# Turning the outputs of a pair of heads with four 128x128 transposes in place of four products with a picking matrix

**Profile.** The page is one execution under the profiler, slowest core; times in us unless marked ns, Lnnn a source line. Parts: engine busy times, 40 slices in busy tenths (PEclk is TensorE's granted clock), DMA queues, the critical chain, the costliest instruction groups (busy, mean ns, idle before and its releaser), DMA issues. The chain is left out here.

```text
span 6112.0 us, 148685 instructions
## 1 busy us (share of the span) xinstructions
PE 5630.2 (92%) x58240; PEld 3146.2 (51%) x58240; DVE 4551.4 (74%) x7565; ACT 4499.7 (74%) x8306; POOL 4249.5 (70%) x4596
## 2 busy tenths in 40 slices
PE   4889999869999999999999999999999999998777
PEld 2555555525555555555555555555555555554445
DVE  5999999956767667667666677676667667775999
ACT  5888878737777777777777777777777777776555
POOL 3655555538888888888888888888888888885111
PEclk8999999979999999999999999999999999999888
DMA  1222222257777777777777777777777777774332
GB/s 44 74 87 90 91 87 85 78 162 220 221 221 219 221 223 219 222 219 224 221 220 223 219 222 222 218 221 219 222 216 222 221 218 222 216 224 149 104 111 90
DMA packets 835630, 1101.26 MB, mean 180 GB/s; under 512 B 69936, under 2 KB 780660, under 8 KB 834932
## 3 DMA queue, kind: packets, MB, share of 16 engines
q1 hardware_dynamic: 834932, 1091.77, 59.1%
HBM read 568.20 MB, written 523.23 MB: 179 GB/s over the span
## 5 line engine op out<-in xcount | busy, mean ns | idle before, releaser
L1116 DVE TENSOR_REDUCE at_mx_sb<-at_mx 128x1 f32<-128x512 f32 x4096 | 2633.4, 684 | 1152.9 <-PE at_mx L1192 1152.7
L1038 ACT ACTIVATE at_p<-at_st 128x512 f32<-128x512 f32 x4096 | 2226.2, 596 | 425.3 <-PE at_st L1162 394.9
L1013 POOL TENSOR_TENSOR at_pos<-at_win,at_one 128x384 f16<-128x384 f32 x2048 | 1694.8, 828 | 624.4 <-DMA at_win<-scr_tab 622.9
L1015 POOL TENSOR_TENSOR at_pos<-at_win,at_pos 128x384 f16<-128x384 f32 x2048 | 1878.9, 917 | 160.5
L1032 ACT ACTIVATE at_tab<-at_tab_bank 128x384 f32<-128x384 f32 x2048 | 1008.7, 493 | 622.1 <-PE at_tab_bank L1204 592.9
L1226 PE MATMUL at_o<-at_p,at_v 128*32 128x256 f32 x16384 | 1308.9, 391 | 0.2
L1179 PE MATMUL at_mx<-at_k,at_q 55*128 55x128 f16 (+3 forms) x6912 | 1029.1, 292 | 2.0 <-DVE at_mx_sb L1116 0.8
L1151 PE MATMUL at_st<-at_q,at_k 55*128 55x512 f16 (+3 forms) x6912 | 1017.6, 295 | 0.8 <-ACT at_p L1038 0.2
L1162 PE MATMUL at_st<-at_ident_h,at_pos 128*128 128x128 f16 x11264 | 966.7, 219 | 0.0
L1162 PEld LDWEIGHTS at_st<-at_ident_h,at_pos 128*128 128x128 f16 x11264 | 736.9, 98 | 75.0 <-issue 57.2
L1204 PE MATMUL at_tab_bank<-at_wt,at_q 51*128 51x384 f16 x2048 | 675.9, 330 | 93.9 <-DMA at_q<-scr_far 31.1
(11 more groups left out here) (187 smaller groups left out, 6540.9 us busy)
## 6 DMA issues: line engine op xcount, KB each, us to landing
scr_tab<-at_tab SPq DMA_DIRECT2D x1024, 384.0 KB, 3.5
at_win<-scr_tab SPq DMA_DIRECT2D x1024, 384.0 KB, 4.2
at_k<-scr_k SPq DMA_DIRECT2D x768, 64.0 KB, 3.0
scr_v<-pj_vp SPq DMA_DIRECT2D x32, 1024.0 KB, 5.3
at_v<-scr_v SPq DMA_DIRECT2D x128, 256.0 KB, 3.1
pj_xl<-in_x SPq DMA_DIRECT2D x32, 512.0 KB, 6.3
scr_x<-pj_xb SPq DMA_DIRECT2D x32, 512.0 KB, 2.9
at_q<-scr_q SPq DMA_DIRECT2D x256, 64.0 KB
```

The source lines that it names most:

```text
L1013: pool.tensor_tensor(part[:, 0:TW], src[:], one[:].to_broadcast([P, TW]), ALU.mult).then_inc(tab_hi, 1)
L1015: pool.tensor_tensor(part[:, LO:WW], src[:], part[:, 0:TW], ALU.subtract).then_inc(tab_lo, 1)
L1038: act.activation(pt[s % PTS][:, hh * CH:(hh + 1) * CH], st[unit(n, s, hh) % RING][:], ACT.Exp)\
L1116: dve.tensor_reduce(mx[i // NT][:, kh, hh * NT + i % NT:hh * NT + i % NT + 1], mx_bank[unit(p, w, hh) % RING][:], AX_X, ALU.max, negate=True)\
```

**Timings so far.**

| what | value |
|---|---|
| time, median of 3 runs | 6122.83 us (6118.51 to 6122.87) |
| profiled execution: its own time, and its span | 6114.85 us, 6112.0 us |
| busy share of the span | PE 92%, DVE 74%, ACT 74%, POOL 70% |
| granted TensorE clock, 3000 to 3300 us | 1.00 of full speed |
| busy in these 300 us (nine pairs) | PE 293.99, DVE 210.31, ACT 231.52, POOL 244.68 us |
| multiplication of the outputs (L1104, 128 times) | 424/752/1170 ns (min/median/max) |
| reciprocal (L1101) | 241/243/253 ns |
| negation of the maxima (L1089, 256 times, 8 elements) | 192/196/944 ns |
| TensorE waits for the negation (L1212): weight load, product | 58.1 us in 139 waits, 30.3 us in 82 |
| TensorE's weight load of a table product (L1204) waits for the copy of the outputs | 53.8 us in 125 waits |
| eight 128x128 float32 transposes of the last stage (L195), one record each | 1.04 us |

**Task.**

```python
def _L0_attn_b_ref(x, Wqkv, bqkv, Wr, br):
    ...
    content = jnp.einsum('bhik,bhjk->bhij', q, k) / scale
    offsets = jnp.clip(idx[None, :] - idx[:, None], -w, w) + w
    rp = jnp.einsum('bhik,rk->bhir', q, Wr) + br
    pos = jnp.take_along_axis(rp, jnp.broadcast_to(offsets, (b, h, s, s)), axis=-1)
    attn = jax.nn.softmax(content + pos, axis=-1)
    out = jnp.einsum('bhij,bhjk->bhik', attn, v)
    return out.transpose(0, 2, 1, 3).reshape(b, s, d)
```

**Patch.** The four products of `at_os` with 68 chosen columns of the identity, which left 272 packed columns in the table bank in the order of the store, become four transposes that fill its 512 columns: 16 groups of 32, of which 17 are of use. ScalarE's copy picks the 17 of each group and writes the same 272 elements. The groups now lie in another order, so VectorE's multiplication, which puts them in the order of the store, is four instructions of 64 elements a partition instead of one of 256.

```diff
--- before.py
+++ after.py
@@ -843,8 +843,8 @@
         win = [m.sb(f"at_win{i}", [P, HP, TW]) for i in range(NTI)]
         pt = [m.sb(f"at_p{i}", [P, S]) for i in range(PTS)]
         os_ = m.sb("at_os", [P, CH])
-        outs = m.sb("at_outs", [P, NTI, HP, HD + 1])
-        rden = m.sb("at_rden", [P, NTI, HP])
+        outs = m.sb("at_outs", [P, NTI * HP, HD + 1])
+        rden = m.sb("at_rden", [P, NTI * HP])
         att = m.sb("at_att", [P, NTI, HP * HD])
         mx = [m.sb(f"at_mx_sb{i}", [P, 2, HP * NT]) for i in range(2)]
         mneg = [m.sb(f"at_mneg{i}", [P, NT, P], F16) for i in range(2)]
@@ -1041,7 +1041,7 @@
             def take_outputs(n):
                 act.wait_ge(out_ready, n + 1)
                 wait_pos(act, att_done, n)
-                act.activation(outs[:].rearrange("p x h v -> p (x h v)"), tab_bank[:, 0:NTI * HP * (HD + 1)], ACT.Identity)\
+                act.activation(outs[:], tab_bank[:].rearrange("p (g w) -> p g w", w=VW)[:, :, 0:HD + 1], ACT.Identity)\
                    .then_inc(out_taken, 1)
 
             def body(n, on):
@@ -1098,11 +1098,17 @@
             def normalise(n):
 
                 dve.wait_ge(out_taken, n + 1)
-                dve.reciprocal(rden[:].unsqueeze(3), outs[:, :, :, HD:HD + 1]).then_inc(rden_done, 1)
+                dve.reciprocal(rden[:].unsqueeze(2), outs[:, :, HD:HD + 1]).then_inc(rden_done, 1)
                 dve.wait_ge(rden_done, n + 1)
                 wait_pos(dve, att_stored, n * 16)
-                dve.tensor_tensor(att[:].rearrange("p x (h v) -> p x h v", h=HP), outs[:, :, :, 0:HD],
-                                  rden[:].unsqueeze(3).to_broadcast([P, NTI, HP, HD]), ALU.mult).then_inc(att_done, 1)
+                for x in range(NT):
+                    half, tt = x // 2, x % 2
+                    g = slice(x * HP * 2, (x + 1) * HP * 2)
+                    ins = dve.tensor_tensor(
+                        att[:].rearrange("p (q2 t2) (h v) -> p t2 h q2 v", q2=2, h=HP)[:, tt * 2 + half],
+                        outs[:, g, 0:HD].rearrange("p (h q2) v -> p h q2 v", h=HP),
+                        rden[:, g].rearrange("p (h q2) -> p h q2", h=HP).unsqueeze(3).to_broadcast([P, HP, 2, HD]), ALU.mult)
+                ins.then_inc(att_done, 1)
 
             def body(n, on):
                 for s in range(STEPS):
@@ -1232,12 +1238,8 @@
 
                 pe.wait_ge(o_copied, n + 1)
                 pe.wait_ge(tab_taken, tables)
-                pick = ident[:].rearrange("p (hh q2 w) -> p q2 hh w", hh=HP, q2=2)[:, :, :, 0:HD + 1]
-                out = tab_bank[:, 0:NTI * HP * (HD + 1)].rearrange("p (q2 tt half hh v) -> p half tt q2 hh v", q2=2, tt=2, half=2, hh=HP)
-                for half in range(2):
-                    for tt in range(2):
-                        x = half * 2 + tt
-                        mm = pe.matmul(out[:, half, tt], os_[:, x * P:(x + 1) * P], pick, start=True, stop=True)
+                for x in range(NT):
+                    mm = pe.transpose(tab_bank[:, x * P:(x + 1) * P], os_[:, x * P:(x + 1) * P], ident[:])
                 mm.then_inc(out_ready, 1)
 
             def body(n, on):
```

**Estimate beforehand.** TensorE, fed by the other engines, was taken to bound the kernel at about 33 us a pair. TensorE's term 0 and VectorE's 1.0 us x 128 = 128 us gave about 6250 us; predicted 6245 us, 8 in 10 between 6165 and 6390.

**Outcome.** Run time went up by 1.6%.

The kernel became slower: 6219.23 us (median, 6216.88 to 6227.81) against 6120.67 us, a ratio of 1.0164 (95% interval 1.0152 to 1.0176), or 98.6 us. For 128 pairs of heads that is 0.77 us a pair. The profiled execution took 6216.88 us, its span is 6214.1 us.

A forecast was written before the change was run, and what follows sets the result against it.

The forecast's parts named there:

- nothing of TensorE's saving would be kept: TensorE's turn of the outputs: ends some 0.5 us sooner a pair, but the next table product waits for ScalarE's copy; term 0.
- nearly all of VectorE's added time would be exposed: VectorE before the reductions, negation and turn of the maxima, for which TensorE already waits: 1.0 us a pair, 128 us.
- GpSimd would slip in between: Gaps between VectorE's four multiplications: a GpSimd operation of 0.83 to 0.97 us can slip in, about 0.7 us a pair.
- the price of the four instructions: VectorE's four multiplications of 64 elements instead of one of 256: 1.0 us a pair, 128 us in all.
- The three further instructions: VectorE's multiplication cut in four: three more instructions cost 0.3 to 0.4 us a pair.
- The waits for GpSimd: Between VectorE's four multiplications: about 0.7 us a pair, from 0.8 intrusions of 0.9 us.
- The strongest way to the other side: GpSimd never slips in, four multiplications cost no more than one, 0.25 us a turn kept: about 6090 us; faster 0.06.

**Why the prediction was right on the direction, and which term was too large.**

**The cause.** The kernel lost 98.6 us (6120.67 to 6219.23 us) mostly because VectorE's four multiplications of 64 elements, each with two operands in SBUF, take turns with GpSimd's instructions up to three times in a pair of heads, where one multiplication of 256 elements did so at most once. Waiting for GpSimd grew by 0.61 us a pair; the three further instructions themselves are 0.18 us; together that is 0.79 us for a measured 0.78. TensorE waits for what VectorE does next, the negation of the maxima, so the time comes through. With only the multiplication cut in four and the turn of the outputs on TensorE left as it was, the kernel took 6214.92 us against 6120.84 us: the whole loss. With four reductions of as many elements in their place, which have one operand and leave out the division, it took 6100.46 us against 6122.01 us: no loss at all.

**That nothing of TensorE's saving would be kept** was right. The transposes free TensorE 0.45 us earlier in each pair (0.54 us to the start of its next products instead of 0.99 us). The next table product waits for ScalarE's copy of the outputs, and that starts behind two exponentials that the change doesn't touch. The waits of the load for the copy went from 53.8 to 110.6 us. With the transposes alone the kernel took 6114.92 us, ratio 0.9994 (0.9984 to 1.0003).

**That nearly all of VectorE's added time would be exposed** was right. From the start of the reciprocal to the start of the negation that TensorE waits for, the trace shows 2.273 us a pair before and 3.054 us after; 0.781 us times 128 is 100 us, for 98.6 us measured. The other versions lie close to the same line:

| VectorE's instructions on the outputs | reciprocal to negation, us | change a pair x 128, us | change of the time, us |
|---|---|---|---|
| one multiplication, transposes | 2.280 | +1 | -6 (within noise) |
| two multiplications | 2.515 | +31 | +23 |
| four multiplications | 3.064 | +101 | +94 |
| four multiplications, transposes | 3.054 | +100 | +99 |
| four reciprocals, transposes | 3.237 | +123 | +116 |
| four reductions, transposes | 2.107 | -21 | -22 |

(The second column is the mean over some 126 pairs of each run's timeline, 2.273 in the kernel before; the kernel with four reciprocals and the one with four reductions leave out the division by the denominator.)

**That GpSimd would slip in between** was right, and was the main term. The trace shows it in single instructions: of one pair's four multiplications, three took 0.21 to 0.23 us and one 937 ns, while a GpSimd instruction of 0.97 us ran that had begun 0.16 us after the first multiplication. Over the run they average 440 ns against a shortest of 209 ns, and each of the 202 of 512 that took over 80 ns more than the shortest ended 77 to 87 ns after the end of a GpSimd instruction. The Trainium skill, in "SBUF — State Buffer", section "SBUF: two separate sides", calls the port pair that the two engines share an exclusive lock, which a VectorE instruction with two SBUF inputs needs against a GpSimd instruction that reads SBUF, and by "Who interferes with whom" there a reduction never needs it. The traces agree in both: 209 to 971 ns for the multiplications, 206 to 223 ns for the reductions at the same place.

**The step that was mis-sized** is the price of the four instructions: 1.0 us a pair was predicted (128 us), 0.78 us was measured, and the time was 6219.23 us where 6245 us was forecast. It has two parts. The three further instructions were put at 0.3 to 0.4 us. From the first of them to the reduction behind, four that wait for nothing take 0.52 us (the four reductions), and one multiplication of 256 that waits for nothing takes 0.34 us (the shortest in the trace of before): 0.18 us more, about half of what was predicted; the number of elements is the same. (The four are reductions of 64 elements, 209 ns each as the multiplications are when nothing holds them up. The shortest four multiplications, in the kernel with nothing else changed, took 0.55 us.) The waits for GpSimd were put at 0.7 us more. From the first multiplication to the next reduction the means are 1.466 us after and 0.684 us before. Less 0.52 and 0.34 us that leaves 0.95 and 0.34 us of waiting, so 0.61 us more. The added lengths of single multiplications give the same: 0.92 us over the shortest in a pair after, 0.32 us before. The prediction's 0.8 intrusions of 0.9 us a pair were about right in number (the second to fourth multiplications waited 109 times in 128 pairs) and too long (0.71 us each). The time stayed inside the predicted 6165 to 6390 us. On the first part, "VectorE: DVE Perf Modes" of the Trainium skill, section "The TRN2 errata — SBUF-src ops pay a fixed extra latency per instruction", has (N + 151)/0.96 ns for a float32 tensor_tensor. The estimate from it for 256 elements is 424 ns, the shortest in the trace of before; for 64 it is 224 ns, where the trace has 209 ns as the shortest and 215 ns as the median, and the measured ones are used here.

**The strongest way to the other side**, in which GpSimd never slips in and half of the turn's saving is kept, would have given 6090 us. The four reductions in place of the multiplications make its first half: nothing waits for GpSimd, and the kernel took 6100.46 us. That time is explained without the second half, as the last row of the table shows.

**It isn't the negation alone.** If the loss were only the delay of the negation, moving the four multiplications three steps later, behind it, would bring all of it back, which was one of two expectations. The kernel took 6266.04 us instead. The waits for the negation did fall, to 53.2 us, but GpSimd works without a pause there, the four multiplications took a median of 837 ns each, and TensorE waited 318.8 us for the banks of maxima that VectorE frees, where it had waited 9.8 us. The cost belongs to the meeting of the two engines, and in both places tried TensorE followed VectorE closely enough to pass it on.

**Which of the pieces wait.** In the changed kernel the first multiplication of a pair waited for GpSimd (over 80 ns more than the shortest) in 93 of 128 pairs, much as the single one did before (97 of 128); the second in 28, the third in 61 and the fourth in 20. So a gap between two pieces doesn't let GpSimd in each time: behind a first one that had waited, the second got through in 85 of 93 pairs. With two multiplications of 128 elements the second waited in 37 of 128, and the kernel took 6143.83 us against 6120.84 us. What decides whether GpSimd or the next piece goes first stays open.

**What to carry to other kernels.**

Before a large instruction is cut in pieces, look at what runs on the engine that it shares a path with. A VectorE instruction with two SBUF operands waits for a GpSimd instruction at most once, and every further piece is a further chance to wait: here 0.95 us of waiting a pair where there had been 0.34. A shorter turn on the busiest engine was worth nothing here, as its next instruction waits for another engine's queue, so read what ends that wait before counting the saved time. If a reordering has to be done, an engine's copy that runs anyway may do it for nothing: in the kernel with the transposes alone ScalarE's copy wrote the packed order from the transposed bank in 405 ns, 403 ns before, and VectorE kept the single multiplication; the kernel took 6114.92 us against 6120.84 us.

**What the runs showed of the hardware that was not expected.**

- VectorE's reciprocal is dear for each element: 243 ns for 16 elements a partition and 493 ns for 64, so (493 - 243)/48 = 5.2 ns an element, where the multiplications went from 209 ns for 64 to 424 ns for 256, 1.1 ns an element (both the shortest). It never waited for GpSimd, busy or not (493 to 555 ns for 512 of 64 elements).
- A 128x128 float32 transpose is one record of TensorE and a product of two float32 operands two: the four transposes occupied it for 0.54 us and the four products of 68 columns for 0.99 us, though the transposes have nearly twice as many columns (128 against 68).
